# Expert 3's rows turned after expert 2's first layer, in a fused attention and mixture-of-experts kernel

### What does this kernel compute?

```python
x = x + tanh(g_xattn[0]) * attention(layernorm(x), ctx_1024, ctx_1024, Wq, Wk, Wv, Wo)
# attention: 16 heads of 8, 512 queries against 154 keys, causal, 2 batches
xt = layernorm(x).reshape(T, D)                      # T = 1024, D = 128
topv, topi = top_k(softmax(xt @ Wr), 2)              # E = 8 experts
topv = topv / sum(topv)
onehot = one_hot(topi, E); rank = cumsum(onehot, 0)
keep = (rank <= capacity) * onehot                   # capacity = 160
w = einsum('tk,tke->te', topv, keep)
h = gelu(einsum('td,edf->etf', xt, W1) + b1)         # F = 512
y = einsum('etf,efd->etd', h, W2) + b2
x = x + tanh(g_ffn[0]) * einsum('te,etd->td', w, y)
```

### What was edited?

Expert 3's rows are turned on TensorE after the whole first layer of expert 2 and no longer between its pieces, and expert 1's results right behind them; expert 4's rows are turned between the pieces of expert 3's first layer. ScalarE's rounding of the rows follows these places, and it no longer makes the rounded half of expert 2's hidden layer, which VectorE now casts. VectorE splits expert 5's weights, the first half of expert 2's hidden layer and expert 3's rows ahead of the first results; the second half of expert 2's hidden layer stands between the results of experts 0 and 1. `ON_CHIP` is 2, `PICKED` 3, `SPLIT_FIRST` 4, `E` 8.

```diff
--- before.py
+++ after.py
@@ -780,7 +780,7 @@
 
             act.activation(gelu_first[:, :], G[:, 0:1], ACT.Gelu)
             act.wait_ge(wo_in, 32)
-            def hidden(e):
+            def hidden(e, then_rows=None):
 
                 if e >= 2:
                     act.wait_ge(h_split, 2 * e - 2)
@@ -788,7 +788,9 @@
                     act.wait_ge(h_ps, FC * e + c + 1)
                     act.activation(hT[:, e % 2, c, :], sc[:, c, 0:SLOTS], ACT.Gelu,
                                    bias=B1[:, e, c:c + 1]).then_inc(h_ready, 1)
-                    if e >= ON_CHIP and c == 1:
+                    if then_rows is not None and c == 1:
+                        high_rows(then_rows)
+                    if e > ON_CHIP and c == 1:
                         act.wait_ge(h_ready, FC * e + 2)
                         act.wait_ge(yT_ps, e - 1)
                         act.activation(hT_part[:, e % 2, 0, 0:2, 0:SLOTS], hT[:, e % 2, 0:2, :],
@@ -805,9 +807,11 @@
             high_rows(ON_CHIP)
             add_bias(1)
             for e in range(ON_CHIP, E):
-                if e + 1 < E:
+                if PICKED < e < E - 1:
                     high_rows(e + 1)
-                hidden(e)
+                hidden(e, PICKED + 1 if e == PICKED else None)
+                if e == ON_CHIP:
+                    high_rows(PICKED)
                 if e > ON_CHIP:
                     add_bias(e - 1)
 
@@ -1275,9 +1279,12 @@
             turn_results(0)
             down(1)
             for e in range(ON_CHIP, E):
-                if ON_CHIP < e < E - 1:
+                if PICKED < e < E - 1:
                     gather(e + 1)
-                up(e, 1 if e == ON_CHIP else e - 2 if e >= ON_CHIP + 2 else None, PICKED if e == ON_CHIP else None)
+                up(e, e - 2 if e > PICKED else None, PICKED + 1 if e == PICKED else None)
+                if e == ON_CHIP:
+                    gather(PICKED)
+                    turn_results(1)
                 if e > ON_CHIP:
                     down(e - 1)
             def pick_results(e, h, pieces=None):
@@ -1668,8 +1675,8 @@
                 for c in chunks:
                     dve.wait_ge(h_ready, FC * e + c + 2)
                     h = hT[:, t, c:c + 2, :]
-                    if e >= ON_CHIP and c == 0:
-                        dve.wait_ge(h_high, e - ON_CHIP + 1)
+                    if e > ON_CHIP and c == 0:
+                        dve.wait_ge(h_high, e - ON_CHIP)
                     else:
                         step(dve.tensor_copy(hT_part[:, t, 0, c:c + 2, 0:SLOTS], h))
                     dve.tensor_tensor(hT_part[:, t, 1, c:c + 2, 0:SLOTS], h, hT_part[:, t, 0, c:c + 2, 0:SLOTS],
@@ -1711,12 +1718,13 @@
             split_hidden(1)
             low_rows(2)
             low_weights(SPLIT_FIRST)
+            low_weights(SPLIT_FIRST + 1)
+            split_hidden(2, (0,))
+            low_rows(3)
             results_and_weights(slice(0, 3))
             results_out(0)
+            split_hidden(2, (2,))
             results_out(1)
-            low_rows(3)
-            split_hidden(2)
-            low_weights(SPLIT_FIRST + 1)
             low_rows(4)
             split_hidden(3)
             low_weights(SPLIT_FIRST + 2)
```

### What did one profiled run look like?

How to read it: one execution, slowest core, us unless ns; L and a number is a source line. 1 busy time by engine, 2 the same in 40 slices (tenths; PEclk the granted TensorE clock), 3 DMA queues, 4 the chain that set the end, 5 groups by cost and what they waited for, 6 DMA issues and landing times.

```text
span 133.9 us, 2253 instructions
## 1 busy us (share of the span) xinstructions
PE 123.0 (92%) x700; PEld 85.5 (64%) x705; DVE 100.9 (75%) x264; ACT 74.2 (55%) x135; POOL 80.1 (60%) x126
## 2 busy tenths in 40 slices
PE   5998988899989999999998989999789999999990
PEld 2443754464554656664427946999669999987680
DVE  5599947766577464649999998799299999697862
ACT  4923676173636081725753778882398797761030
POOL 6769869999998723103157878872047576883000
PEclk9999999999999999999999999999999999999999
DMA  3899891000450000000029911111760100101725
GB/s 94 253 230 212 235 262 59 5 0 10 149 157 0 0 5 0 0 0 0 2 50 301 369 55 59 42 40 40 123 185 29 36 23 30 52 33 37 234 84 157
DMA packets 18922, 12.23 MB, mean 91 GB/s; under 512 B 3324, under 2 KB 16895, under 8 KB 18912
## 3 DMA queue, kind: packets, MB, share of 16 engines
q1 hardware_dynamic: 16800, 9.33, 27.4%
q0 software_dynamic: 992, 1.86, 4.0%
q10 hardware_dynamic: 1120, 0.92, 2.0%
HBM read 7.25 MB, written 5.06 MB: 92 GB/s over the span
## 4 chain that ended last, share of the span: by engine, by line
PE 53%; DVE 15%; POOL 12%; issue 9%; DMA 6%; SPq 1%; ACT 1%; POOLq 0%; DVEq 0%
PE sc L1235 6%; PE av L966 6%; PE turn L910 6%; DVE top L1369 5%; POOL slots L578 5%; PE av L1251 4%; PE av L974 4%; PE turn L1290 4%; PE sc L1251 3%; PE turn L923 3%; DMA X<-x 3%; PE turn L929 2%; PE sc L942 2%; POOL shared L505 2%; DMA slots<-rows,slot_of 2%
## 5 line engine op out<-in xcount | busy, mean ns | idle before, releaser
L1369 DVE TENSOR_REDUCE top<-turn 128x3 fp32r<-128x462 f32 (+2 forms) x44 | 26.2, 606 | 13.6 <-PE turn L910 7.4
L621 POOL DMA_INDIRECT results<-p,result_of x15 | 17.3, 1152 | 13.5 <-DVE p L1658 8.6
L715 ACT ACTIVATE p_all<-sc 128x1024 f32<-128x1024 f32 x16 | 15.5, 1022 | 16.6 <-PE sc L942 16.6
L910 PE MATMUL turn<-shared,q_all 128*128 128x462 f32 (+2 forms) x44 | 20.3, 468 | 2.5 <-DVE top L1369 0.8
L578 POOL DMA_INDIRECT slots<-rows,slot_of x16 | 17.6, 1100 | 8.2 <-issue 7.6
L1235 PE MATMUL sc<-q_all,w_all 128*128 128x320 f32 x96 | 17.9, 322 | 0.1
L789 ACT ACTIVATE late<-sc,B 128x320 f32<-128x320 f32 x32 | 14.9, 522 | 1.9 <-PE sc L1235 1.8
L910 PEld LDWEIGHTS turn<-shared,q_all 128*128 128x128 f32 x44 | 8.3, 189 | 10.8 <-ACT q_pack_all L678 3.8
L1235 PEld LDWEIGHTS sc<-q_all,w_all 128*128 128x128 f32 x96 | 14.2, 188 | 1.1 <-DVE q_all L1648 0.7
L1675 DVE TENSOR_TENSOR shared<-late,shared 128x640 fp32r<-128x640 f32 x16 | 13.1, 822 | 0.3
L569 POOL TENSOR_SCALAR_AFFINE_SELECT p_all<-p_all 128x512 f32<-128x512 f32 x7 | 4.5, 637 | 8.2 <-ACT p_all L715 8.2
(11 more groups left out here) (256 smaller groups left out, 280.8 us busy)
## 6 DMA issues: line engine op xcount, KB each, us to landing
W<-w SPq DMA_DIRECT2D x8, 256.0 KB, 3.1
p_all<-w SPq DMA_DIRECT2D x8, 256.0 KB, 4.6
slots<-slot SPq DMA_DIRECT2D x1, 1386.0 KB, 10.4
results<-zeros SPq DMA_DIRECT2D x2, 512.0 KB, 9.3
parts_all<-slots SPq DMA_DIRECT2D x5, 198.0 KB, 2.9
X<-x SPq DMA_DIRECT2D x2, 256.0 KB, 3.6
xn_all<-results SPq DMA_DIRECT2D x2, 256.0 KB, 4.0
xn_all<-results ACTq DMA_DIRECT2D x2, 256.0 KB, 4.2
```

Of the source, the lines that this page charges most:

```text
L621: nc.gpsimd.indirect_dma_start(out=results, out_offset=bass.IndirectOffsetOnAxis(ap=result_of[0:m, e, n:n + 1], axis=0), in_=y[0:m, e % 2, ...
L715: act.activation(p0[:, t, heads, :], sc[:, heads, :], ACT.Exp, scale=SCALE).then_inc(sc_free, 1)
L910: mm = pe.matmul(o, qT[:, 0, b, qt * P:qt * P + P], kTr[:, b, h0:h0 + nh, 0:keys], start=True, stop=(qt >= 2), skip_group_check=True)
L1369: dve.tensor_reduce(top[:, qt, h0:h0 + nh, 3 * HD], ps[:, 0:nh * keys].rearrange("p (h k) -> p h k", h=nh), AX.X, ALU.max).then_inc(turn_f ...
```

### What were the times without the change?

| | before |
|---|---|
| median of 3 runs, us | 136.82 (135.87 to 136.83) |
| the profiled execution's own time, us | 136.11 |
| its span in the profile, us | 133.9 |
| TensorE matmuls, busy us (share of the span) | 123.0 (92%) |
| VectorE | 100.9 (75%) |
| ScalarE | 74.2 (55%) |
| GpSimd | 80.1 (60%) |
| chain of waits, by engine | PE 53%, DVE 15%, POOL 12%, issue 9%, DMA 6% |
| granted TensorE clock | at least 9 tenths in every slice of the span |

### Faster or slower?

The kernel now needs 0.63% less time.

| | before | after |
|---|---|---|
| median of 6 runs, us | 136.38 (135.87 to 136.83) | 135.67 (135.51 to 135.76) |
| ratio after to before | | 0.9937, 95% interval 0.9918 to 0.9957 |
| span of the profiled execution, us | 133.9 | 133.2 |
| TensorE matmuls, busy us | 123.0 | 122.6 |
| VectorE / ScalarE / GpSimd, busy us | 100.9 / 74.2 / 80.1 | 101.6 / 73.6 / 78.7 |

The kernel is 0.6% faster, and its runs lie closer together: 0.25 us apart in place of 0.96. Now the profile after: the timelines of TensorE, VectorE and ScalarE where the change acts (start, length, engine, line, operation, operands, count, and in brackets the idle time before and what ended it).

What follows compares the result with a forecast made beforehand. TensorE bounds the kernel; its unbroken stretch begins 1.4 us earlier, less about 0.57 us for expert 4's turning, leaving 0.85: 136.8 less 0.85 to 0.9 is 135.9 us, 135.0 to 136.8 in 8 cases of 10.

Steps and rivals of the forecast that it cites:

- the blocked third matmul of expert 3's first layer: TensorE, waiting for VectorE's remainder of expert 3's rows: starts near 97.6 in place of 99.02 us, 1.4 us earlier.
- expert 4's rows turned inside the layer: TensorE, expert 3's first layer: turning them there costs about 0.57 us and leaves 0.85 us of gain.
- twelve matmuls at 1.73/10 us each: TensorE, expert 2's first layer: runs through from 93.93 to about 95.7 us, just when expert 3's rows have landed (95.66).
- four GELUs to 96.6 us: ScalarE, expert 2: four of 0.47 us from about 94.7, then rounding expert 3's rows, 0.44 us, to 97.0.
- VectorE's relief: VectorE's dense stretch loses one 1.2 us job, expert 5's weights, so the gain should stand to the end.
- The other side: Expert 1's results leave VectorE 2.0 us later; if GpSimd's sending or buffers hold later results, 138.1 us; slower by over 1%: 0.06.

Runs made afterwards that it cites:

- the first experiments: Four kernels beside the one before: TensorE's and ScalarE's order alone 138.52 us, VectorE's alone 136.23; whole change with expert 5's weights back 135.81, with ScalarE's cast back 135.8.

### Why was the prediction right?

The forecast was 135.9 us, 0.85 to 0.9 less than a kernel before of 136.8; measured were 135.67 us, 0.71 less than a kernel before of 136.38, and 1.6 less on another chip.

**The main cause.** Behind expert 3's first layer TensorE is busy almost without a gap (in the profile after, without any from 98.3 to 110 us), so the time follows the moment at which expert 3's first layer is done. It ended at 100.75 us before and at 100.05 after, 0.70 us earlier, and the span fell by that, from 133.9 to 133.2. Two things held it back before: VectorE made the remainder of expert 3's rows only at 98.48, behind the first results, and TensorE turned expert 3's rows in the middle of expert 2's first layer and expert 4's ahead of expert 3's, and waited for both to land (0.68 and 0.26 us). Either cure alone does little. With VectorE's new order alone the span was 133.95 against 134.25 of the kernel before; with the new order of TensorE and ScalarE alone it was 134.4 in the one execution at full clock, and about 136 in the three others; with both it was 133.15 (medians, but for the single executions).

**The step that carried the forecast.** It put the blocked third matmul of expert 3's first layer near 97.6 us in place of 99.02 and took 0.57 us off for expert 4's rows turned inside the layer. VectorE's remainder ran from 97.15 for 0.49 us, and the blocked matmul started at 97.70, 1.32 us earlier than before. The layer ended 0.70 us earlier, so filling in expert 4's rows cost the other 0.62 us, of which 0.42 was the turning itself. In the profile on the other chip, where expert 3's rows did not hold up the chain, the layer ended at 99.89. One sum on the way doesn't come out: twelve matmuls at 1.73/10 us each from 93.93 would end at 96.0 and not at the 95.7 that was written; they ended at 95.84. The price per matmul was read from ten that took 1.73 us behind the stop; unbroken, twelve take 1.76 in the chain after.

**Slightly off: who gates.** The forecast had ScalarE busy with four GELUs to 96.6 us, the rows waiting for it. In the first profile the rows landed at 95.96 and not at 95.66, and ScalarE idled 0.27 us for them; in the second they had landed and ScalarE went straight from the GELUs to the rows, at 96.53. Both paths end within some tenths of each other. That ScalarE lies on this path is shown by giving it back the 0.74 us cast of expert 2's half: expert 3's first layer began 0.46 us later and the span was 0.45 us longer.

**Hardly needed: VectorE's relief.** The forecast counted on one 1.2 us job less in VectorE's dense stretch for the gain to stand. With expert 5's weights put back into that stretch the kernel took 135.81 us in place of 135.67: nearly all of the 1.2 us found room.

**The other side.** Expert 1's results left VectorE at 100.09 in place of 98.02, 2.1 us later, as the forecast said; but GpSimd still sent expert 2's results earlier than before (106.75 against 107.34), so the delay was used up: before, GpSimd had idled 1.32 us ahead of these, which VectorE made at 106.09 and now makes at 104.57. So the 138.1 us that the forecast named for this way did not come; that figure is the 2.0 us added to the profiled execution's 136.11 and not to the 136.8 that the forecast itself went from.

**What the forecast did not see.** It took the kernel before from one profiled execution. Before the change the landing of expert 4's rows stood ahead of a layer that was on the path, and the spans ran from 133.8 to 135.5 us over the executions at full clock on two chips; after it they ran from 133.0 to 133.4. That the landings make the spread is read from profiles of the variants (with VectorE's order alone the chain came over that landing, at 98.12 us, where TensorE could go on at 97.77 before, and with expert 4's rows turned ahead of the layer TensorE waited 1.39 us for them), not from every run of the kernel before.

There is a second landing, and it may weigh more. Before the change the remainder of expert 3's rows stood behind the weights of the results, and these waited 2.42 us for a transfer that landed at 96.55. In the profile of the whole change on the other chip the same weights start at 97.70, again right behind their transfer, about a microsecond later, and the remainder, now ahead of them, is done. A landing as late as that in the kernel before would put the remainder up to a microsecond later (an estimate from these two times; no such execution of the kernel before was profiled). It fits that VectorE's new order alone narrowed the spans to 133.7 to 134.2 us, against 133.8 to 134.8 before on the same chip. The shares of the two landings in the spread were not separated.

The forecast also counted nothing outside the span, where 0.35 us of the gain went: the time was 2.2 us above the span before and 2.55 after. That it still came within 0.15 to 0.2 us of the measured gain is partly luck. Beside the first experiments the median span of the kernel before was 134.25 us, 0.35 above the profiled 133.9 that the sum was made from, and this just made up for the 0.35 us lost outside the span; on the other chip, where that span was 135.05, the two did not cancel and the gain was 1.6 us.

### What carries over to other kernels?

When one engine runs without gaps to the end, look for the last thing that it waits for, and then for the second and the third: a gate that several engines hold together opens only when each of them has moved, and here each cure alone was worth 0.3 us or less than nothing. Work whose data comes from a transfer of uncertain landing is better filled in between work whose operands are there than put ahead of it, and the same holds for work that stands behind another wait in an engine's order; both together cut the spread of the runs as well as their median. Where differences are some tenths of a microsecond, compare the traces' positions and spans beside the times.

### What did the hardware show that was not expected?

**A wait of 1.35 us on TensorE can cost more than itself.** With the order of TensorE and ScalarE alone, and with expert 4's rows turned ahead, TensorE idled 1.35 and 1.39 us, and the granted clock then stood at half (1.2 in place of 2.4 GHz) until about 102.6 and 102.3 us; twelve matmuls took 3.55 us in place of about 2, and three executions of the first of these kernels 138.5 to 139.0 us, where the one at full clock took 136.97. With VectorE's order alone an idle time of 1.10 us in the same stretch did not bring it. Over all executions with a clock on record the lower mean clock (0.987) came in six of the eleven of these two kernels, in one of 40 of the kernel before, and in none of the 43 of the others. So the long wait and the lower clock go together; whether the executions at full clock had waits as long is not known, since none of them was profiled, and what decides is not shown. The Trainium skill, "TensorE: Matmul & The Clock Gate", section "HAM oscillation — how this bites in real kernels", describes matmuls that run at the lower clock after a wait for a transfer; the trace agrees (0.50 of full speed from 100.00 to 102.30 us after the 1.39 us wait for expert 4's rows). There the waits are longer than the work between them and come with every tile; here a single, shorter wait went before it.

**The time outside the span comes in two sizes.** The kernel before took 2.2 us more than its span in 39 of 40 executions, the whole change 2.5 to 2.6 in all 12, the variant with ScalarE's cast 2.2 in all 9, the one with VectorE's order alone 2.2 in nine and 2.7 in three, and the other three variants 2.5 to 2.7 in all 21. It doesn't follow the span and no view of the profile reaches there; what sets it stays open.
